# Four small stages of a transformer kernel: work of VectorE given to GpSimd and ScalarE, and a top-k shift in three operations

## The edit

For four small stages (`LATE_STAGES`: q1 of b = 1, and mlp1, qkv2 and q2 of b = 0) GpSimd does the addition to X ahead of the stage, the normalised rows, and in the query and key stages the remainder and its cast (the middle part); the multiplication by the gate stays on VectorE. Three of the copies of the turned attention output go to ScalarE (`LATE_TURNS`). The shift of a top-k step takes three operations of VectorE and not four, with a negation on GpSimd. The lengths in the plan change with it.

```diff
+LATE_STAGES = ((1, 1), (0, 2), (0, 3), (0, 4))
+LATE_TURNS = (("s", 1), ("x", 0), ("s", 2))
...
     def small(b, t, after):
+        late = (b, t) in LATE_STAGES
+        if late:
+            add("POOL", ("lateadd", b, t), 1.3, after, rank)
+            after = [(("lateadd", b, t), 0.15)]
         add("DVE", ("stats", b, t), 0.85, after, rank)
         add("POOL", ("root", b, t), 1.1, [(("stats", b, t), 0.15)], rank)
-        add("DVE", ("rows", b, t), 0.65, [(("root", b, t), 0.15)], rank)
+        rows_made = ("laterows" if late else "rows", b, t)
+        add("POOL" if late else "DVE", rows_made, 1.0 if late else 0.65, [(("root", b, t), 0.15)], rank)
...
+            if (b, t + 1) in LATE_STAGES:
+                add("DVE", ("mlpgate", b, t), 0.6, [(("down", b, t), 0.2)], rank, None, [("down", b, t)])
+                return [(("mlpgate", b, t), 0.15)]
...
-        add("DVE", ("rem", b, t), 1.5 if both else 0.75, [(("vals", b, t), 0.15)], rank)
+        if late:
+            add("POOL", ("laterem", b, t), 2.2 if both else 1.1, [(("vals", b, t), 0.15)], rank)
+        else:
+            add("DVE", ("rem", b, t), 1.5 if both else 0.75, [(("vals", b, t), 0.15)], rank)
...
-                add("DVE", ("known", l, n), 1.0 if kind == "topk" else 0.3, known + free, soon - 0.5)
+                add("DVE", ("known", l, n), 0.8 if kind == "topk" else 0.3, known + free, soon - 0.5)
...
-        add("DVE", ("turnC", l, a), 0.45, [(("turn", l, a), 0.2)] + ([(("proj", l, a - 1), 0.1)] if a > 0 else []), -1500, None,
-            [("turn", l, a)])
+        add("ACT" if (l, a) in LATE_TURNS else "DVE", ("turnC", l, a), 0.45,
+            [(("turn", l, a), 0.2)] + ([(("proj", l, a - 1), 0.1)] if a > 0 else []), -1500, None, [("turn", l, a)])
...
+        if (b, after_it) in LATE_STAGES:
+            add("DVE", ("xgate", l, a), 0.55, [(("proj", l, a), 0.2)], -1500, None, [("proj", l, a)])
+            return [(("xgate", l, a), 0.15)]
...
+                    if lanes[l].steps[n][3] == "topk":
+                        pool.tensor_scalar(whole, least_shift[:, n % 2, :], -1.0, None, ALU.mult).then_inc(negated, 1)
+                        pool.wait_ge(negated, n + 1)
...
+                def late_add(b, t):
...
+                    x = X[:, b * QT:(b + 1) * QT, :]
+                    pool.tensor_tensor(x, x, gated[b], ALU.add).then_inc(late_added, 1)
+
+                def late_rows(b, t):
+                    pool.wait_ge(root_ready, nth("root", b, t))
+                    for i in range(QT):
+                        last = pool.tensor_scalar(normed[b][:, i, :], X[:, b * QT + i, :], mean_var[b][:, i, 0:1],
+                                                  inverse[b][:, i:i + 1], ALU.subtract, ALU.mult)
+                    last.then_inc(late_rows_ready, 1)
+
+                def late_remain(b, t):
...
+                    for k in range(n):
+                        pool.tensor_tensor(remains[b][k], value[b][k], parts[b][k][:, 0, :], ALU.subtract).then_inc(late_part, 1)
+                    for k in range(n):
+                        pool.wait_ge(late_part, begun + k + 1)
+                        last = pool.tensor_copy(parts[b][k][:, 1, :], remains[b][k])
+                    last.then_inc(late_mids_ready, 1)
...
+                def copy_out(l, a):
+                    act.wait_ge(out_turned[l], nth("turn", l, a))
+                    if a > 0:
+                        act.wait_ge(y_ready[l], nth("proj", l, a - 1))
+                    act.activation(o_norm_t[l][:, :], bank("turn", l, a)[:, 0:T], ACT.Copy).then_inc(out_copied[l], 1)
...
                         dve.scalar_tensor_tensor(stat[l][:, 3, :], least, -1.0, biggest, ALU.mult, ALU.max).then_inc(link, 1)
-                        dve.tensor_scalar(stat[l][:, 2, :], biggest, -1.0, EXP_SPAN, ALU.mult, ALU.add).then_inc(link, 1)
-                        dve.wait_ge(link, 3 * n + 1)
-                        dve.scalar_tensor_tensor(stat[l][:, 4, :], stat[l][:, 3, :], TIE_MARGIN, least, ALU.mult, ALU.subtract
+                        dve.wait_ge(link, 2 * n + 1)
+                        dve.scalar_tensor_tensor(stat[l][:, 4, :], stat[l][:, 3, :], -TIE_MARGIN, least, ALU.mult, ALU.add
                                                  ).then_inc(link, 1)
-                        dve.wait_ge(link, 3 * n + 3)
-                        dve.tensor_tensor(stat[l][:, n % 2, :], stat[l][:, 2, :], stat[l][:, 4, :], ALU.min).then_inc(shift_known, 1)
+                        if n >= 2:
+                            dve.wait_ge(negated, n - 1)
+                        dve.wait_ge(link, 2 * n + 2)
+                        dve.scalar_tensor_tensor(least_shift[:, n % 2, :], biggest, EXP_SPAN, stat[l][:, 4, :], ALU.subtract, ALU.max
+                                                 ).then_inc(shift_known, 1)
```

More of the change, by code:

```diff
@@ L426, in small @@
         one = "early" if b == 0 and t < 2 else "one"
+        late = (b, t) in LATE_STAGES
+        if late:
+            add("POOL", ("lateadd", b, t), 1.3, after, rank)
+            after = [(("lateadd", b, t), 0.15)]
         add("DVE", ("stats", b, t), 0.85, after, rank)
         add("POOL", ("root", b, t), 1.1, [(("stats", b, t), 0.15)], rank)
-        add("DVE", ("rows", b, t), 0.65, [(("root", b, t), 0.15)], rank)
-        add("PE", ("turnx", b, t), 0.7, [(("rows", b, t), 0.15)], rank, (one, ("turnx", b, t)))
+        rows_made = ("laterows" if late else "rows", b, t)
+        add("POOL" if late else "DVE", rows_made, 1.0 if late else 0.65, [(("root", b, t), 0.15)], rank)
+        add("PE", ("turnx", b, t), 0.7, [(rows_made, 0.15)], rank, (one, ("turnx", b, t)))
         add("ACT", ("xt", b, t), 0.6, [(("turnx", b, t), 0.2)], rank, None, [("turnx", b, t)])
@@ L451, in small @@
         add("ACT", ("vals", b, t), 1.9 if both else 1.0, [(("projqk", b, t), 0.2)], rank, None, [("projqk", b, t)])
-        add("DVE", ("rem", b, t), 1.5 if both else 0.75, [(("vals", b, t), 0.15)], rank)
-        add("POOL", ("lo", b, t), 1.4 if both else 0.7, [(("rem", b, t), 0.15)], rank)
+        if late:
+            add("POOL", ("laterem", b, t), 2.2 if both else 1.1, [(("vals", b, t), 0.15)], rank)
+        else:
+            add("DVE", ("rem", b, t), 1.5 if both else 0.75, [(("vals", b, t), 0.15)], rank)
+        add("POOL", ("lo", b, t), 1.4 if both else 0.7, [(("laterem" if late else "rem", b, t), 0.15)], rank)
         if both:
@@ L560, in attend @@
         add("PE", ("turn", l, a), 0.7, [(("norm", l, 4 * a + 3), 0.15)], -1500, (one, ("turn", l, a)))
-        add("DVE", ("turnC", l, a), 0.45, [(("turn", l, a), 0.2)] + ([(("proj", l, a - 1), 0.1)] if a > 0 else []), -1500, None,
-            [("turn", l, a)])
+        add("ACT" if (l, a) in LATE_TURNS else "DVE", ("turnC", l, a), 0.45,
+            [(("turn", l, a), 0.2)] + ([(("proj", l, a - 1), 0.1)] if a > 0 else []), -1500, None, [("turn", l, a)])
         add("PE", ("proj", l, a), 1.5, [(("turnC", l, a), 0.15)], -1500, (one, ("proj", l, a)))
+        after_it = STAGES.index({"s": ("qkv1", "qkv2"), "x": ("q1", "q2", "q3")}[l][layer]) + 1
+        if (b, after_it) in LATE_STAGES:
+            add("DVE", ("xgate", l, a), 0.55, [(("proj", l, a), 0.2)], -1500, None, [("proj", l, a)])
+            return [(("xgate", l, a), 0.15)]
         add("DVE", ("addx", l, a), 1.0, [(("proj", l, a), 0.2)], -1500, None, [("proj", l, a)])
@@ L725, in net @@
         left = {l: sb(f"left_{l}", [128, HQ * QT]) for l in LANES}
+        least_shift = sb("least_shift", [128, 2, HQ * QT])
         partial = sb("partial", [128, 2, 4, HQ * QT])
@@ L768, in net @@
         s_ready, s_free, seconds_ready, first_ready = per_lane("s_ready"), per_lane("s_free"), sem("seconds_ready"), sem("first_ready")
-        link, shift_known = sem("link"), sem("shift_known")
+        link, shift_known, negated = sem("link"), sem("shift_known"), sem("negated")
         pool_step, parts_ready, shift_turned, shift_copied = (
@@ L777, in net @@
         x_added = per_lane("x_added")
+        late_added, late_rows_ready, late_part, late_mids_ready = (
+            sem(name) for name in ("late_added", "late_rows_ready", "late_part", "late_mids_ready"))
         v_loaded, v_rest_loaded = per_lane("v_loaded"), sem("v_rest_loaded")
@@ L782, in net @@
             sem(name) for name in ("qk_made", "vals_ready", "remain_part", "mids_ready", "split_ready", "v_projected", "v_ready"))
-        up_made, silu_ready, gelu_ready, swiglu_ready, down_made, mlp_gated, mlp_added = (
-            sem(name) for name in ("up_made", "silu_ready", "gelu_ready", "swiglu_ready", "down_made", "mlp_gated", "mlp_added"))
+        up_made, silu_ready, gelu_ready, swiglu_ready, down_made, mlp_added = (
+            sem(name) for name in ("up_made", "silu_ready", "gelu_ready", "swiglu_ready", "down_made", "mlp_added"))
+        mlp_gated = [sem(f"mlp_gated{b}") for b in range(B)]
         stored = [sem(f"stored{b}") for b in range(B)]
@@ L802, in wait_for @@
             kind, at = work[0], work[1]
```

(66 more changed lines are left out.)

## The computation

```python
# layer 1
h = _ln(x) * (1 + sc_msa) + sh_msa
x = x + _self_attn(h, ...) * g_msa            # windows of 64, qkv1
h = _ln(x) * (1 + sc_mca) + sh_mca
x = x + _topk_cross_attn(h, context, ...) * g_mca   # q1: softmax over the 16 largest of 1601 scores
h = _ln(x) * (1 + sc_mlp) + sh_mlp
x = x + _swiglu(h, ...) * g_mlp               # mlp1
# layer 2
x = x + g_sa * (_attend(q, k, v) @ sa_proj_w + sa_proj_b)   # qkv2
x = x + (_attend(q, k, v) @ ca_proj_w + ca_proj_b)          # q2, over the context
x = x + g_ff * (gelu(...) @ fc2_w + fc2_b)                  # mlp2
# layer 3
return x_q + (out @ Wp + bp)                  # q3, over the context
```

## Where the time went without the edit

| | |
|---|---|
| median of 3 runs | 1029.89 us |
| profiled execution: own time, span | 1033.54 us, 1031.7 us |
| TensorE busy | 821.5 us (80%) |
| VectorE busy | 762.7 us (74%) |
| ScalarE busy | 660.0 us (64%) |
| GpSimd busy | 156.0 us (15%) |
| spans of the 8 cores | 1017.3 to 1031.7 us |
| granted clock of the 8 cores | 0.898 to 0.913 |

### One profiled run, no edit

How to read it: one execution, slowest core, us unless ns; L and a number is a source line. 1 busy time by engine, 2 the same in 40 slices (tenths; PEclk the granted TensorE clock), 3 DMA queues, 4 the chain that set the end, 5 groups by cost and what they waited for, 6 DMA issues and landing times.

```text
span 1031.7 us, 27065 instructions; the slowest of 8 cores (1017.3 to 1031.7 us)
## 1 busy us (share of the span) xinstructions
PE 821.5 (80%) x11064; PEld 480.7 (47%) x11064; DVE 762.7 (74%) x1217; ACT 660.0 (64%) x1260; POOL 156.0 (15%) x408
## 2 busy tenths in 40 slices
PE   5549884745767767787776889997999999999997
PEld 4427663523333334333342333464555666566664
DVE  6735032489998989999898996757577688788870
ACT  4132222412777768886663689875777798788896
POOL 3120421123332324100001000001000000000000
PEclk9569776855899989999888899998999899999999
DMA  8678114243324343321103021313132224223200
GB/s 209 112 165 216 50 37 108 70 86 74 78 64 112 83 95 83 74 52 27 37 1 93 2 71 44 80 38 93 39 95 65 67 62 107 53 58 81 51 4 7
DMA packets 73984, 75.91 MB, mean 74 GB/s; under 512 B 10233, under 2 KB 66103, under 8 KB 71736
## 3 DMA queue, kind: packets, MB, share of 16 engines
q1 hardware_dynamic: 73862, 74.19, 30.4%
HBM read 50.20 MB, written 23.86 MB: 72 GB/s over the span
## 4 chain that ended last, share of the span: by engine, by line
PE 44%; DVE 19%; ACT 9%; issue 8%; DMA 5%; SPq 2%; POOL 1%; DVEq 0%; ACTq 0%; POOLq 0%
PE net_psum L1096 12%; PE net_psum L1049 11%; PE net_psum L1069 9%; ACT net_probs L1270 6%; DVE net_space L1379 6%; DVE net_top_a L1375 5%; DVE net_top_b L1395 4%; PE net_psum L1077 2%; DVE net_stat_s L1389 1%; ACT net_space L1257 1%; DMA net_side_space<-ctx_turned 1%; PE net_psum L1171 1%; DMA net_side_space<-ctx_normed 1%; PE net_psum L1191 1%; SPq L333 1%
## 5 line engine op out<-in xcount | busy, mean ns | idle before, releaser
L1270 ACT ACTIVATE net_probs<-net_psum,net_exp_bias_plain 128x512 f32<-128x512 f32 (+1 forms) x464 | 284.5, 690 | 64.2 <-PE net_psum L1069 62.1
L1389 DVE TENSOR_REDUCE net_partial<-net_psum 128x1 f32<-128x512 f32 (+1 forms) x416 | 252.3, 663 | 51.9 <-PE net_psum L1049 51.2
L1049 PE MATMUL net_psum<-ks_cross,qs_cross 128*32 128x512 bf16 (+3 forms) x2304 | 222.9, 340 | 50.1 <-DVE net_space L1379 41.9
L1069 PE MATMUL net_psum<-qs_cross,ks_cross 128*32 128x256 bf16 (+1 forms) x3680 | 229.1, 274 | 20.6 <-ACT net_probs L1270 13.7
L1096 PE MATMUL net_psum<-net_probs,net_values_x 128*32 128x256 f32 (+1 forms) x2496 | 172.8, 391 | 14.1 <-ACT net_probs L1270 11.7
L1069 PEld LDWEIGHTS net_psum<-qs_cross,ks_cross 128*32 128x32 bf16 (+1 forms) x3680 | 127.5, 98 | 100.0 <-ACT net_probs L1270 37.6
L1270 ACT ACTIVATE net_probs<-net_psum,net_exp_bias_topk 128x512 f32<-128x512 f32 (+1 forms) x208 | 134.8, 687 | 37.3 <-PE net_psum L1077 36.4
L1257 ACT ACTIVATE net_space<-net_psum 128x512 bf16<-128x512 f32 (+1 forms) x208 | 116.7, 598 | 28.5 <-PE net_psum L1069 28.2
L1049 PEld LDWEIGHTS net_psum<-ks_cross,qs_cross 128*32 128x32 bf16 (+1 forms) x2304 | 76.1, 97 | 117.1 <-DVE net_space L1379 45.2
L1375 DVE MAX8 net_top_a<-net_psum 128x8 f32<-128x1601 f32 x64 | 116.6, 1822 | 17.4 <-PE net_psum L1049 17.2
L1395 DVE MAX8 net_top_b<-net_space 128x8 f32<-128x1601 f32 x64 | 116.9, 1826 | 1.7
(11 more groups left out here) (260 smaller groups left out, 898.5 us busy)
## 6 DMA issues: line engine op xcount, KB each, us to landing
ks_cross<-k_cross SPq DMA_DIRECT2D x72, 300.2 KB
k_cross<-net_side_space SPq DMA_DIRECT2D x30, 192.0 KB
net_values_x<-v_cross SPq DMA_DIRECT2D x12, 432.0 KB, 3.5
v_cross<-net_side_rows SPq DMA_DIRECT2D x30, 144.0 KB
qs_cross<-q_parts SPq DMA_DIRECT2D x24, 150.0 KB, 6.9
q_parts<-w_mod_sb SPq DMA_DIRECT2D x15, 192.0 KB, 2.2
q_parts<-w_first_sb SPq DMA_DIRECT2D x15, 192.0 KB, 2.5
ks_self<-k_self SPq DMA_DIRECT2D x48, 48.0 KB
```

What stands on the lines that cost most here:

```text
L1049: last = pe.matmul(out[s0:s1, at:at + c1 - c0], qs[l][g][0:ROWS_ALL, h, qt * 128 + s0:qt * 128 + s1], ks[l][g][0:ROWS_ALL, h, c0:c1], star ...
L1069: last = pe.matmul(bank("st", l, n, u)[s0:s1, i * width:(i + 1) * width], ks[l][g][0:ROWS_ALL, h, c * 128 + s0:c * 128 + s1], qs[l][g][0:R ...
L1270: act.activation(probs[0:p, slot["probs", l, n, c][0], q0:q0 + BANK], bank("st", l, n, u)[0:p, :], ACT.Exp, bias=exp_bias["topk" if kind = ...
L1389: dve.tensor_reduce(out, psum[:, first_bank, 0:k * width].rearrange("p (k n) -> p k n", k=k), AX.X, ALU.max, negate=True).then_inc(s_free[ ...
```

## Expected

VectorE was taken to bound about 200 to 570 us, TensorE from 600 us on. About 7 us leave VectorE, 70% counted as 5 us, stage latency even: 1029.9 less 5 is 1025 us, between 1016 and 1033.

## Measured

The kernel needs nearly the same time, 0.36% less.

The changed kernel took 1028.08 us (median of 20 runs) beside 1031.08 us (20 runs) for the kernel before. The ratio is 0.9964, 95% interval 0.9947 to 0.998: 3.7 us less (2.1 to 5.5). In a second session it was 0.9953 (0.9928 to 0.9978). Both ratios leave out executions in which one die ran at a lower clock.

What follows compares the result with a forecast made beforehand.

Steps and rivals of the forecast that it cites:

- What leaves VectorE, about 7 us: Top-k stretch, about 200 to 570 us: additions 1.4, normalisations 2.0, remainders and casts 2.1, output copies 1.0, shift 0.8 us leave VectorE.
- One shift operation less, 0.8 us: Top-k steps: one of four shift operations leaves VectorE in eight shifts, about 0.1 us each, 0.8 us in all.
- 70% of the 7 us comes back, 5 us: Top-k stretch: only 5 us gained, as VectorE already waited for TensorE and the last stage runs near 600 us.
- The latency of the small stages is even: First sequence's chain: slower GpSimd (0.25 us per addition, perhaps 1.4 for qkv2) offsets no longer standing behind 1.8 us scans.
- What is gained by 600 us reaches the end, since TensorE's work doesn't change: From 600 us on TensorE is the limit with unchanged work, so the earlier 5 us should reach the end.
- The rival, a reordering that costs 3 to 5 us: Reordered queues make VectorE stand still two or three more times, 3 to 5 us each: about 1034 us; slower had 0.18.

## Review

### Why the prediction came out right in its time, and where its steps missed

The prediction was 1025 us from 1029.9, 5 us less; measured were 3.7 us less (2.1 to 5.5), and 4.8 in a second session. The main cause is the one it named: VectorE bounds the stretch in which the top-k is found, and the work of four small stages was taken out of its queue. With the same order of all queues but that work back on VectorE, the whole gain was gone: 1.0016 of the kernel before (0.9991 to 1.0041), against 0.9964 (0.9947 to 0.998) with the work moved. The other figures below are from traces, means of eight cores of one execution each, known to about 1 us.

**What leaves VectorE, about 7 us: right in sum.** The mean of the cores is 762.6 us busy before and 755.3 after, 7.3 less.

**One shift operation less, 0.8 us: mis-sized, it is nothing.** Counted was one operation of about 0.1 us in eight steps. But two of the four operations overlapped, and the three wait for each other in a row. The kernel before, VectorE's timeline, from the first shift operation to the next scan, 0.49 us:

```profile
447.95 0.17 DVE L1405 SCALAR_TENSOR_TENSOR net_stat_x<-net_top_b,net_top_a 128x8 f32<-128x8 f32 x1
448.04 0.17 DVE L1406 TENSOR_SCALAR net_stat_x<-net_top_a 128x8 f32<-128x8 f32 x1
448.15 0.17 DVE L1408 SCALAR_TENSOR_TENSOR net_stat_x<-net_stat_x,net_top_b 128x8 f32<-128x8 f32 x1
448.36 0.17 DVE L1411 TENSOR_TENSOR net_stat_x<-net_stat_x 128x8 f32<-128x8 f32 x1
448.44 1.82 DVE L1375 MAX8 net_top_a<-net_psum 128x8 f32<-128x1601 f32 x1
```

The changed kernel, 0.50 us in this step and 0.92 in another, where a wait of 0.46 us came between:

```profile
251.60 0.17 DVE L1480 SCALAR_TENSOR_TENSOR net_stat_x<-net_top_b,net_top_a 128x8 f32<-128x8 f32 x1
251.81 0.17 DVE L1482 SCALAR_TENSOR_TENSOR net_stat_x<-net_stat_x,net_top_b 128x8 f32<-128x8 f32 x1
252.02 0.17 DVE L1487 SCALAR_TENSOR_TENSOR net_least_shift<-net_top_a,net_stat_x 128x8 f32<-128x8 f32 x1
252.10 1.83 DVE L1450 MAX8 net_top_a<-net_psum 128x8 f32<-128x1601 f32 x1
```

With only the output copies and the shift changed, the stretch from the first to the last scan stayed at 398.2 us, as before.

**70% of the 7 us comes back, 5 us: right in size, in part by luck.** The scans alone became 9.1 us shorter (398.2 to 389.1), but the work of TensorE that had run beside them was then left over. From the first scan to the store of the values for the last self-attention, about 92 us behind the last scan, the gain is 5.0 us (490.1 to 485.1). Beside the new order with the work on VectorE (491.5 us) it is 6.4 us, for 6.2 us less of VectorE busy in the scans. That looks like one for one, but it has two parts. With dead work that nobody waits for put on VectorE in place of the moved work, the time was 488.2 us. So about 3.1 us come from VectorE's time and about 3.3 from the next step, which the prediction had put at nothing.

**The latency of the small stages is even: missed.** GpSimd is indeed slower (an addition 0.73 us beside 0.42, the remainders and casts of qkv2 2.0 us together, where 2.6 were counted). But not standing behind a scan is worth more: about 3 us (491.5 to 488.2; in the scans alone 394.6 to 392.2), an estimate from one execution of each kernel.

**What is gained by 600 us reaches the end, since TensorE's work doesn't change: this step failed.** The time from the last scan to the end grew from 421.0 us to 424.0 and 426.2 in two executions, by two losses. First, TensorE's work doesn't change in sum, but it moved: about 5 us of it ran behind the scans and not beside them, where TensorE is full, and the first 92 us there became 4.1 us longer. Second, the new plan put a load of keys, three transfers of 300.2 KB, ahead of the sends of the shift rows of the last self-attention, 6 KB each. The first send landed after 5.86 us, TensorE waited 1.6 to 5.2 us for it on the eight cores, and the granted clock was 0.68 in the 12 us behind the send, where it was 0.93 before. That self-attention took 34.3 us and not 31.4. With that one load issued behind the sends, the wait is gone on every core, the self-attention takes 31.0 us, and the kernel 0.9934 of the kernel before (0.9903 to 0.9965). That this shortens the whole kernel is not shown by the times, since the changed kernel beside it had 0.9953 (0.9928 to 0.9978).

**The rival, a reordering that costs 3 to 5 us:** its kind came true, its place was wrong. It was feared among the scans, as new standstills of VectorE; there the new order took most of one such wait of 4.55 us away. Its cost of about 3 us stood in the last self-attention.

What stays open: with only the output copies and the shift changed, the kernel took 0.9954 of the time before (0.9932 to 0.9976), with no gain in the scans and a tail of 417.8 us. So an order can be worth as much as the measured gain, for no reason that was found. That the small stages alone have a tail of 423.7 us without the wait is explained by the work left over (3.6 us). They took 0.9922 of the time before (0.9894 to 0.995), less than the whole change; that fits the changed kernel without the keys ahead of the sends (0.9934), but isn't shown by more than that.

### What to carry to other kernels

When an engine bounds a stretch, work taken from its queue can pay nearly one for one (6.4 us for 6.2 here), even on an engine that takes up to twice as long for it, if that engine is idle. About half of that was the time itself, and half that the small work no longer stood behind scans of 1.8 us. A stretch that becomes shorter may only leave work over for the next: read the gain at a point where the other engines have caught up (9.1 us at the last scan here, 5.0 us 92 us later). Where a planner fixes all queues, a change of lengths also moves work that has nothing to do with the change: compare the queues of before and after far behind the changed stage, those of the transfers too, and run the new order with the old engines as a control. Few operations in a row that wait for each other aren't cheaper than one more that overlaps.

### What the runs showed of the hardware

- A small transfer issued behind large ones was late by several microseconds: 6 KB landed after 5.86 us with 900 KB issued 3.6 us ahead of it from the same queue, and after 1.96 and 2.10 us without. The Trainium skill, "DMA: Bandwidth & Descriptors", section "Issuing engines are not separate DMA queues", says that transfers of all issuing engines run on the same 16 DMA engines and interleave. No run here used another issuing engine; that another time of issue takes the wait away is shown.
- GpSimd took 1.7 times as long as VectorE for a sum of two tiles (725 ns and 424), 1.4 times for a cast to bf16 (395 and 289), and 2.3 times for a subtraction and product with two values per row (798 and 340). The Trainium skill, "GPSIMD Engine Reference", section "4.1 Engine selection", puts an elementwise operation with two inputs at about twice VectorE's time, and one with one input at about the same rate. The trace agrees with the first roughly (1.7), and differs from the second for the cast (1.4) and the rows (2.3); the measurement decides.
- The scans on VectorE were not slowed by more work on GpSimd beside them: a MAX8 took 1820 ns on average in the changed kernel and 1822 before, with GpSimd busy 97.6 and 82.2 us in the scans.
- Operations of VectorE on 128x8 values started about 0.1 us apart when the second didn't need the first (447.95, 448.04) and 0.2 us apart when it did (448.15, 448.36), at a length of 0.17 us each.
